# Decoder layer with experts: top-two selection cut into three parts, and down projections of experts 9 to 13 moved to other chunks

## The edit

`top_two` is cut into three functions with the same instructions. For batch 0 they run in steps 33, 34 and 35 instead of all in step 33; for batch 1 behind chunks 19, 20 and 21 instead of all behind chunk 19. The transpose of the weights and the bias product of batch 0 go one step later. The places of the down projections come from a table `DOWN_AT` (chunk: expert pass). Passes 0 to 9 stay before chunks 8, 10, ..., 26; passes 10, 11, 12 and 13 go before chunks 27, 28, 29 and 30 (before: 10 at chunk 28, 11 at chunk 30, 12 and 13 behind the last chunk). `combine(m)` runs on VectorE behind the chunk after the one at which `down(m)` is issued. Passes 14 and 15 stay behind the last chunk. The waits inside `down` are as they were.

```diff
-        BACKGROUND = {..., 31: ("xn3", 0), 32: ("router", 0), 35: ("cwT", 0), 36: ("bias", 0)}
+        BACKGROUND = {..., 31: ("xn3", 0), 32: ("router", 0), 36: ("cwT", 0), 37: ("bias", 0)}
...
+        DOWN_AT = {**{NC * m: m - AHEAD for m in range(AHEAD, 13)}, 26: 9, 27: 10, 28: 11, 29: 12, 30: 13}
...
-            def top_two(b):
+            def best_scores(b):
 
                 tt = slice(2 * b, 2 * b + 2)
                 dve.wait_ge(ex_ready, b + 1)
...
                 for t in tiles_of(b):
                     last = nc.vector.max(top[:, t, :], sc[:, t, :])
                 link(last)
+
+            def best_experts(b):
+
+                tt = slice(2 * b, 2 * b + 2)
                 for t in tiles_of(b):
                     last = nc.vector.max_index(topi[:, t, :], top[:, t, :], sc[:, t, :])
...
+
+            def expert_weights(b):
+
+                tt = slice(2 * b, 2 * b + 2)
                 for k in range(2):
                     last = nc.vector.tensor_tensor(hw[:, k, tt, :], hit[:, k, tt, :], top[:, tt, k:k + 1].to_broadcast([P, 2, NE]), ALU.mult)
...
+            TOP_TWO = (best_scores, best_experts, expert_weights)
...
             def expert_chunk(n):
                 expert_half(n)
-                if n % NC == NC - 1 and n // NC >= AHEAD:
-                    combine(n // NC - AHEAD)
+                if n - 1 in DOWN_AT:
+                    combine(DOWN_AT[n - 1])
...
-                if g == ROUTER_STEP + 1:
-                    top_two(0)
+                if ROUTER_STEP < g <= ROUTER_STEP + 3:
+                    TOP_TWO[g - ROUTER_STEP - 1](0)
...
-                if n == ROUTER_CHUNK:
-                    top_two(1)
+                if ROUTER_CHUNK <= n < ROUTER_CHUNK + 3:
+                    TOP_TWO[n - ROUTER_CHUNK](1)
             activate(NX * NC - 1)
-            for m in range(NX - AHEAD, NX):
+            for m in range(NX - 2, NX):
                 combine(m)
...
             def chunk(n):
 
-                if n % NC == 0 and n // NC >= AHEAD:
-                    down(n // NC - AHEAD)
+                if n in DOWN_AT:
+                    down(DOWN_AT[n])
                 up(n)
...
-            for m in range(NX - AHEAD, NX):
+            for m in range(NX - 2, NX):
                 down(m)
```

More of the change, by code:

```diff
@@ L209, in build @@
         X1_STEP = 2
-        BACKGROUND = {5: ("xn2", 1), 6: ("q2", 1), 27: ("o2T", 0), 28: ("y2", 0), 31: ("xn3", 0), 32: ("router", 0), 35: ("cwT", 0), 36: ("bias", 0)}
+        BACKGROUND = {5: ("xn2", 1), 6: ("q2", 1), 27: ("o2T", 0), 28: ("y2", 0), 31: ("xn3", 0), 32: ("router", 0), 36: ("cwT", 0), 37: ("bias", 0)}
         Y2_STEP, ROUTER_STEP = (g for g in sorted(BACKGROUND) if BACKGROUND[g][0] in ("y2", "router"))
```

## What the kernel has to compute

```python
x = x + self_attention(layernorm(x))       # 8 heads, window 32, sink
x = x + cross_attention(layernorm(x), ctx) # 16 heads of 8, 512 keys, per batch of 256 rows
x = x + ffn(layernorm(x))
def ffn(h):                                 # 512 tokens, 8 experts, FI = 256
    scores = softmax(h @ router_weight.T + router_bias)
    topk_w, topk_idx = top_k(scores, 2)
    gu = einsum('th,ehn->ten', h, gate_up_proj) + gate_up_bias
    gate, up = minimum(gu[..., :256], 7), clip(gu[..., 256:], -7, 7)
    act = (up + 1) * gate * sigmoid(1.702 * gate)
    down = einsum('tei,eih->teh', act, down_proj) + down_bias
    return (take_along_axis(down, topk_idx[:, :, None], axis=1) * topk_w[:, :, None]).sum(axis=1)
```

## Baseline

| | |
|---|---|
| median of the runs | 166.9 us (165.73 to 168.79) |
| profiled execution, own time | 167.33 us |
| its span in the profile | 165.5 us |
| TensorE busy | 126.4 us (76%) |
| VectorE busy | 121.7 us (74%) |
| ScalarE busy | 80.2 us (48%) |
| GpSimd busy | 49.3 us (30%) |
| mean granted TensorE clock | 0.907 |

### Profiler output for the unedited kernel

The page is one execution under the profiler, slowest core; times in us unless marked ns, Lnnn a source line. Parts: engine busy times, 40 slices in busy tenths (PEclk is TensorE's granted clock), DMA queues, the critical chain, the costliest instruction groups (busy, mean ns, idle before and its releaser), DMA issues.

```text
span 165.5 us, 3163 instructions
## 1 busy us (share of the span) xinstructions
PE 126.4 (76%) x1108; PEld 78.3 (47%) x1108; DVE 121.7 (74%) x301; ACT 80.2 (48%) x176; POOL 49.3 (30%) x96
## 2 busy tenths in 40 slices
PE   0179993291362839789898899799999999599972
PEld 0057692160210313334333435355577799479962
DVE  5544978722477858687696896866568999999982
ACT  3011766020000526767786687678644465256620
POOL 8340061900004020220211213233334555255530
PEclk9999999759555556999999999999999999999999
DMA  5999004703681004040000000000000000001001
GB/s 128 349 392 278 5 4 81 166 6 60 108 176 38 4 4 65 7 67 6 0 4 10 0 4 4 4 0 4 0 2 2 0 4 0 0 0 32 2 0 36
DMA packets 8255, 8.49 MB, mean 51 GB/s; under 512 B 808, under 2 KB 6320, under 8 KB 8240
## 3 DMA queue, kind: packets, MB, share of 16 engines
q1 hardware_dynamic: 7952, 7.47, 18.5%
q10 hardware_dynamic: 288, 0.82, 1.6%
HBM read 4.75 MB, written 0.26 MB: 30 GB/s over the span
## 4 chain that ended last, share of the span: by engine, by line
PE 44%; DVE 29%; issue 10%; POOL 7%; ACT 5%; DMA 3%; SPq 0%; DVEq 0%; POOLq 0%; ACTq 0%
PE ps L988 8%; DVE m L735 6%; PE ps L948 6%; PE ps L963 5%; PE ps L1003 4%; PE ps L1022 4%; PE ps L1006 4%; DVE big L716 3%; DMA xs<-x 3%; DVE big L697 3%; DVE xbo L727 3%; DVE xn L524 3%; PE ps L837 2%; ACT big L473 2%; DVE big L700 2%
## 5 line engine op out<-in xcount | busy, mean ns | idle before, releaser
L735 DVE TENSOR_REDUCE m<-ps 128x2 f32<-128x1024 f32 x32 | 38.3, 1223 | 15.3 <-PE ps L948 15.0
L448 ACT ACTIVATE pT<-ps 128x512 f32<-128x512 f32 x64 | 34.7, 598 | 4.9 <-PE ps L963 4.5
L314 POOL TENSOR_TENSOR big<-big 128x256 f32<-128x256 f32 x32 | 25.0, 782 | 31.1 <-DVE big L700 31.1
L948 PE MATMUL ps<-kst,qst 64*128 64x512 bf16 x64 | 20.9, 459 | 4.1 <-issue 2.6
L963 PE MATMUL ps<-qst,kst 64*128 64x256 bf16 x128 | 21.4, 289 | 0.9 <-ACT pT L448 0.8
L1003 PE MATMUL ps<-xnT,wexp 128*128 128x256 f32 x64 | 20.2, 397 | 1.7 <-DVE big L697 1.7
L988 PE MATMUL ps<-pT,vaug 128*32 128x256 f32 x256 | 20.9, 399 | 0.0
L473 ACT ACTIVATE big<-ps,bup 128x256 f32<-128x256 f32 x32 | 15.1, 470 | 11.5 <-PE ps L1006 11.2
L1006 PE MATMUL ps<-xnT,wexp 128*128 128x256 f32 x64 | 19.0, 379 | 0.0
L477 ACT ACTIVATE big<-big 128x256 f32<-128x256 f32 x32 | 13.2, 414 | 10.2 <-DVE big L697 9.7
L1022 PE MATMUL ps<-wexp,big 128*128 128x128 f32 x128 | 17.1, 278 | 1.2 <-DVE xbo L727 1.2
(11 more groups left out here) (126 smaller groups left out, 165.2 us busy)
## 6 DMA issues: line engine op xcount, KB each, us to landing
wexp<-gu SPq DMA_DIRECT2D x1, 2048.0 KB, 11.0
kst<-kparts SPq DMA_DIRECT2D x16, 128.0 KB, 3.3
qst<-qparts SPq DMA_DIRECT2D x16, 64.0 KB, 2.5
ctx_sb<-ctxT ACTq DMA_DIRECT2D x1, 512.0 KB, 5.0
w<-pack SPq DMA_DIRECT2D x1, 412.0 KB, 5.5
w<-pack ACTq DMA_DIRECT2D x1, 290.0 KB, 3.7
xs<-x SPq DMA_DIRECT2D x2, 128.0 KB, 4.5
out<-xbo SPq DMA_DIRECT2D x2, 128.0 KB, 1.9
```

Of the source, the lines that this page charges most:

```text
L314: nc.gpsimd.tensor_tensor(gu3[:, n % 2, :], g1[:, n % 2, :], u3[:, n % 2, :], ALU.mult).then_inc(gu3_ready, 1)
L448: nc.scalar.activation(pT2[:, g % RING, 1 - k:4:2, :], psb(4 + k).rearrange("p (j q) -> p j q", j=2), ACT.Exp, scale=float(HD2) ** -0.5).t ...
L735: nc.vector.tensor_reduce(m2[:, qt, 2 * pair:2 * pair + 2], ps[:, s2_bank(g):s2_bank(g) + 2, :], AX.X, ALU.max).then_inc(m2_ready, 1)
L948: last = mm(psb(s2_bank(g) + s), qst[half, pair, b, qt * P:(qt + 1) * P], kst[half, pair, b * SK:(b + 1) * SK], start=True, stop=True)
```

## Timing with the edit

Run time went up by 6.1%.

The changed kernel takes 177.13 us (median of 6 runs, 175.6 to 178.53) against 169.13 us for the kernel before (6 runs, 165.73 to 170.0); the ratio is 1.061, 95% interval 1.047 to 1.075: slower, above the 172.5 us of the prediction and outside its range. Executions of one kernel fall into faster and slower ones, and each ratio here compares the faster ones alone (176.4 against 166.3 us on average), while the medians are over all runs, so that the two medians divided give another number.

A forecast was written before the change was run, and what follows sets the result against it. The prediction took the end to decide, with TensorE and VectorE nearly full: 7.1 us lost there, less 1.5 us from the selection, gives 5.6 us slower, 172.5 us, range 170.3 to 175.0.

The forecast's parts named there:

- The loop at the end: Down projections 11 to 13 each wait for the combine behind the chunk before: three turns of 3.8 us, 7.1 us lost.
- its other side: At the end, waits met earlier than read: TensorE stays full, three downs fill the 1.16 us gap, about 165.2 us.
- Batch 1: VectorE is full and its work unchanged: Selection of batch 1 cut in three: VectorE is full with unchanged work, so only 0.3 us gained.
- the clock as a risk for the end: At the end, TensorE idle half of each turn could fall to the lower clock, adding 2 to 3 us.
- Batch 0: ScalarE's wait of 1.51 us is cut: Selection of batch 0 cut in three: ScalarE's 1.51 us wait at one gate read shrinks, about 1.2 us gained.

## Looking back

### Why the prediction was right on the end and wrong on the total

The change makes the kernel 6.1% slower (ratio 1.061; medians of all runs 177.13 and 169.13 us), and the main cause is the loop that the moved down projections form at the end. Moved are those of passes 10 to 13; the title's pass 9 keeps its place. A down projection (down m) writes its product to a bank of PSUM, and VectorE's addition (combine m) frees that bank. With one down per chunk and two banks, each of downs 11, 12 and 13 waits for the combine of two passes back, which VectorE makes behind the chunk just before, and on the in-order TensorE the gate and up products that VectorE needs next stand behind that down. The stretch from combine 8 to the last combine grew from 11.92 to 19.16 us. With the new places of the downs alone, and the selection in one piece, it is 19.16 us too and the kernel is 4.7% slower. Two ways of opening the loop show that it is the cause. With a third bank for the down products the stretch is 13.24 us, and with the two products issued ahead of the down, on two banks, 13.88 us.

Point by point:

- *The loop at the end, three turns of 3.8 us, 7.1 us lost.* Right, in mechanism and size: the combines lie 3.83, 3.83 and 3.84 us apart, and the stretch lost 7.24 us. The first 1.0 of the 7.24 us lies ahead of the three turns, from combine 8 to combine 9 (3.84 us against 2.83 before), where down 10 now stands before the products of chunk 27. The prediction had combine 9 that much later ("about 154.6") and gave no reason. The time of its other side, 165.2 us, does not follow from its terms (166.9 - 1.16 - 1.5 = 164.2 us); nothing measured depends on it. The clock did not fall in the loop: TensorE was at work for 6.85 of 11.50 us, and the granted clock was 1.00 throughout.

```profile
155.50:167.00 11.50, 6.85 (x40) 5.47 (x40) 4.89 (x16) 2.50 (x7) 2.35 (x4) 1.00 0.01 1
```

- *Batch 1: VectorE is full and its work unchanged, so 0.3 us are gained.* This step failed, and it is the larger part of the miss (2.6 of 3.9 us by the terms): the stretch from the first instruction of the selection of batch 1 to combine 8 grew from 10.04 to 12.35 us, 2.3 us lost. I costed VectorE's work and did not look for what waits on the last part. With the parts behind chunks 19, 20 and 21 the combined weights are written 4.8 us after the first instruction of the selection (144.10 - 139.34) where it was 2.3 us, while their transpose keeps its place before the products of chunk 23. TensorE stood 2.36 us for it, where its longest wait in this stretch was 1.68 us before, and the clock granted afterwards was 0.50 (1.2 GHz) for about three microseconds; before, it was 1.00 throughout. With the selection in parts alone, and nothing moved at the end, the stretch is 12.36 us, so the loss is the selection's. Extra products in TensorE's idle time, with the wait kept, held the clock at 1.00 and brought it to 10.61 us: 1.75 of 2.32 us were the clock. With the transpose one chunk later it was 10.86 us, also at clock 1.00, against 10.04 us before. I named the clock as a risk for the end, where TensorE works half of each turn, and not here, where one idle stretch is longer.
- *Batch 0: ScalarE's wait of 1.51 us is cut, 1.2 us are gained.* This step failed too: nothing was gained from the selection of batch 0 to that of batch 1 (38.04 us before, 38.01 after). The wait did fall, to 0.46 us, and at the gate read of chunk 9 the changed kernel was 0.79 us ahead (19.43 us after the first instruction of the selection before, 18.64 us in the changed kernel). At the next combine it was ahead by 0.01 us. Between the two lies one instruction. In the kernel before, VectorE's activation started ahead of GpSimd's multiplication:

```profile
123.25 0.42 DVE L716 SCALAR_TENSOR_TENSOR big<-big 128x256 f32<-128x256 f32 x1
...
123.47 0.78 POOL L314 TENSOR_TENSOR big<-big 128x256 f32<-128x256 f32 x1 [0.85 <-DVE big L700]
```

  and in the changed one just behind it:

```profile
121.34 0.73 POOL L315 TENSOR_TENSOR big<-big 128x256 f32<-128x256 f32 x1 [0.85 <-DVE big L711]
121.38 0.97 DVE L727 SCALAR_TENSOR_TENSOR big<-big 128x256 f32<-128x256 f32 x1 [0.17 <-ACT big L478]
```

  It starts 0.26 us later against its clamp (0.21 us behind the clamp's start before, 0.47 after) and takes 0.97 us in place of 0.42: 0.81 us, all of the gain. All six measured kernels whose selection is in parts show 0.97 us here, and the two with the selection in one piece 0.42 us. The Trainium skill, page "SBUF — State Buffer", section "SBUF: two separate sides", says that VectorE, with two inputs from SBUF, and GpSimd take one port pair in turn, each for a whole instruction. By that rule the activation, which reads two SBUF tiles, has to wait for the multiplication once it comes second, and the trace agrees: it takes 0.97 in place of 0.42 us and ends 0.28 us behind the multiplication. In the other order the trace shows little of it: the multiplication, second there, takes 0.78 us against 0.73 us. What makes it come second, the 0.26 us, is not shown; no run isolates it.

The sum with the measured terms: 7.2 + 2.3 + 0.0 = 9.5 us, where I had 7.1 - 0.3 - 1.2 = 5.6 us. The direction and the cause of most of it were right; both terms for the selection were wrong, one in its sign. The predicted 172.5 us lies 4.6 us under the measured median; 3.9 us of that are these terms. The other 0.7 us lies in the spread of the medians: the 166.9 us that the prediction started from were the median of three runs, and six runs gave 169.13 us.

What stays open: with three banks the end is still 1.3 us longer than before the change (13.24 against 11.92 us). The trace places 1.0 us of it between combine 8 and combine 9 (3.84 against 2.83 us), but no run takes it apart. With the clock held at 1.00 the stretch of the selection is still 0.6 us (extra products) or 0.8 us (transpose moved) longer than before, and no run takes that apart either.

### What to carry to other kernels

Before work is packed closer, count the buffers against the new distance: a product that reuses a bank two passes back needs that bank's reader to be done well before it is issued, and on an in-order engine look at what stands behind it. With the next products issued ahead of the waiting downs, TensorE's waits for combines fell from 6.5 to 1.0 us on the same two banks. The Trainium skill, page "Perfetto Trace Analysis", section "Matmul Optimizations", asks that all eight PSUM banks be in use. Here bank 6 lay idle at the end, and using it for the down products took 5.9 us off. And when a small computation is cut up to free one engine, look up who waits for its last part, and move that consumer with it; batch 0's transpose was moved, batch 1's was not.

### What the runs showed of the hardware that I had not expected

- One wait of 2.36 us on TensorE was followed by about three microseconds at granted clock 0.50 (1.2 GHz), while one of 1.68 us in the same place of the kernel before was not, and 11.5 us with waits of 1.84 us, each followed by about 2 us of products, ran at 1.00 throughout. By stretch of the changed kernel:

```profile
141.00:143.00 2.00, 0.89 (x4) 0.43 (x3) 1.90 (x11) 0.82 (x3) 0.79 (x2) 1.00 0.00 0
143.00:145.00 2.00, 0.75 (x5) 0.71 (x6) 1.90 (x10) 0.61 (x3) 0.78 (x1) 1.00 0.00 0
145.00:146.00 1.00, 1.00 (x6) 0.89 (x5) 1.00 (x4) 0.63 (x2) 0.79 (x1) 0.62 0.00 0
146.00:147.00 1.00, 1.00 (x7) 1.00 (x6) 0.92 (x5) 0.53 (x2) 0.42 (x1) 0.50 0.00 0
```

  The moment varies: here the clock falls 1.0 us after TensorE has started again, 0.7 us after in the kernel with the selection alone in parts, and 0.1 us before it starts in the one with the products ahead of the down. Either way the slow instructions stand behind the wait, not in it, and a chain of waits that ends at them does not name it.
- The start of a two-input VectorE instruction 0.04 us behind a GpSimd multiplication instead of 0.22 us ahead of it cost 0.55 us (0.97 against 0.42 us), the same in all six kernels that show that order.
